# Two expert lists ordered by expert index, with 70 tiles a list instead of 71

**Profile.** How to read it: one execution, slowest core, us unless ns; L and a number is a source line. 1 busy time by engine, 2 the same in 40 slices (tenths; PEclk the granted TensorE clock), 3 DMA queues, 4 the chain that set the end, 5 groups by cost and what they waited for, 6 DMA issues and landing times. The chain is left out here.

```text
span 1029.2 us, 23280 instructions
## 1 busy us (share of the span) xinstructions
PE 853.9 (83%) x6326; PEld 560.7 (54%) x6326; DVE 722.3 (70%) x1891; ACT 647.2 (63%) x1306; POOL 610.0 (59%) x635
## 2 busy tenths in 40 slices
PE   2169999989889889789889899863199999899996
PEld 1024445434435434334344443342199999899996
DVE  2157888798698698598788778852466777576764
ACT  3358698677677777767768756721065566556653
POOL 2303375358668658747857857677554555465554
PEclk9669999999999999999999999975599999999999
DMA  5863303404404404402411420251454343333331
GB/s 168 204 136 82 83 22 83 103 27 116 126 22 121 126 22 121 128 23 73 121 56 50 130 69 32 72 172 56 124 131 125 104 110 89 97 103 110 97 110 34
DMA packets 82127, 97.14 MB, mean 94 GB/s; under 512 B 14639, under 2 KB 65466, under 8 KB 82000
## 3 DMA queue, kind: packets, MB, share of 16 engines
q1 hardware_dynamic: 70512, 71.66, 27.6%
q0 software_dynamic: 10048, 22.18, 6.7%
q10 hardware_dynamic: 1440, 1.78, 0.6%
HBM read 40.90 MB, written 25.98 MB: 65 GB/s over the span
## 5 line engine op out<-in xcount | busy, mean ns | idle before, releaser
L648 DVE SCALAR_TENSOR_TENSOR probs<-ps_s,cap 128x1024 f32<-128x1024 f32 x256 | 304.3, 1214 | 70.6 <-PE ps_s L413 46.6
L499 ACT ACTIVATE probs<-probs 128x1024 f32<-128x1024 f32 x256 | 262.5, 1052 | 69.7 <-DVE probs L648 68.5
L1157 ACT ACTIVATE hidT<-ps_h,b_now 128x128 f32<-128x128 f32 x568 | 162.3, 369 | 111.8 <-PE ps_h L1117 70.7
L413 PE MATMUL ps_s<-q_stack,k_stack 128*128 128x512 f32 x512 | 168.1, 445 | 49.8 <-DMA k_stack<-ctx_n 28.5
L896 POOL TENSOR_TENSOR ctx_n<-ctx_n,prod 128x512 f32<-128x512 f32 x112 | 145.1, 1295 | 44.6 <-DVE prod L670 40.1
L1117 PE MATMUL ps_h<-xT,w_now 128*128 128x128 f32 x1136 | 151.8, 277 | 3.8 <-DVE xT L1176 3.8
L1127 PE MATMUL ps_y<-probs,hidT 128*128 x1136 | 151.2, 276 | 0.1
L1117 PEld LDWEIGHTS ps_h<-xT,w_now 128*128 128x128 f32 x1136 | 139.8, 194 | 4.0 <-DVE xT L1176 4.0
L423 PE MATMUL ps_c<-probs,v_sb 128*32 128x512 f32 x1024 | 141.3, 625 | 0.5 <-ACT ctx_sb L505 0.5
L432 PE MATMUL ps_d<-probs,place 128*32 128x512 f32 x1024 | 135.2, 600 | 7.1 <-ACT den_sb L511 7.1
L1127 PEld LDWEIGHTS ps_y<-probs,hidT 128*128 128x128 f32 x1136 | 138.7, 193 | 0.7 <-issue 0.6
(11 more groups left out here) (136 smaller groups left out, 1034.8 us busy)
## 6 DMA issues: line engine op xcount, KB each, us to landing
q_stack<-part SPq DMA_DIRECT2D x128, 128.0 KB
k_stack<-part SPq DMA_DIRECT2D x112, 128.0 KB
rows<-sorted_scratch SPq DMA_DIRECT2D x71, 129.0 KB, 2.1
rows<-sorted_scratch SPq DMA_DIRECT2D x71, 65.0 KB, 1.9
rows<-mid_scratch SPq DMA_DIRECT2D x71, 64.0 KB, 2.2
x_in<-x_dram SPq DMA_DIRECT2D x8, 512.0 KB, 4.0
x_res<-x_dram SPq DMA_DIRECT2D x8, 512.0 KB, 5.1
xy<-adjT_dram SPq DMA_DIRECT2D x6, 512.0 KB, 4.1
```

The lines of the kernel that those rows point to most:

```text
L413: last = pe.matmul(ps_s[hp][:, n, :], k_stack[par][:, h, j * P:(j + 1) * P], q_stack[par][:, h, half * NQ:(half + 1) * NQ], start=True, st ...
L499: act.activation(buf, buf, ACT.Exp).then_inc(probs_ready, 1)
L648: dve.scalar_tensor_tensor(out=probs[:, u % RING, 2 * hp:2 * hp + 2, :], in0=ps_s[hp][:, :, :], scalar=-CLIP, in1=c, op0=ALU.max, op1=ALU. ...
L1157: act.activation(hidT[:, n % 2, m, :], ps_h[n % 2][m // 2][:, m % 2 * P:m % 2 * P + P], ACT.Gelu, bias=b1_now[:, n % 4, m:m + 1]).then_inc ...
```

**Old kernel.**

- median time: 1027.8 us
- the profiled execution's own time: 1031.25 us
- its span: 1029.2 us
- PE busy: 853.9 us (83%)
- DVE busy: 722.3 us (70%)
- ACT busy: 647.2 us (63%)
- POOL busy: 610.0 us (59%)
- mean granted TensorE clock: 0.937 of full speed

**Reference program.**

```python
x = x + _L0_gnn_ref(_layernorm(x, axis=-1), adj, ...)
x = x + _L0_ffn_ref(_layernorm(x, axis=-1), ...)

def _L0_ffn_ref(x, Wg, bg, W1, b1, W2, b2):
    xf = x.reshape(-1, D)                          # 8192 tokens of 128
    gate_logits = xf @ Wg + bg                     # 8 experts
    top_w, top_i = jax.lax.top_k(gate_logits, 2)
    top_w = jax.nn.softmax(top_w, axis=-1)
    w_dense = jnp.sum(jax.nn.one_hot(top_i, E) * top_w[..., None], axis=1)
    out = jnp.zeros_like(xf)
    for e in range(E):
        h = jax.nn.gelu(xf @ W1[e] + b1[e], approximate=False)   # 512 hidden
        out = out + w_dense[:, e:e + 1] * (h @ W2[e] + b2[e])
    return out.reshape(B, L, D)
```

**Modification.** The first list now holds each token under that of its two experts with the lower index, and the second list under the other one. The lower index is never 7 and the higher never 0, so a list has at most seven experts with rows, and TP goes from 71 to 70. VectorE takes the smaller and the larger of the two indices and two flags that say whether the best expert is the lower or the higher one. The weights are 1 and e = exp(second logit - first logit), each over 1 + e; with the flags, max(e, flag) puts the 1 or the e into each list. That is four small operations more in `choose` and three in `entries`, and a chained step more in the former.

```diff
--- before.py
+++ after.py
@@ -39,7 +39,7 @@
 K_PARTS = (0, 0, 1, 1)
 RG = 12
 CAP = B * N + P
-TP = B * N // P + EX - 1
+TP = B * N // P + EX - 2
 NT = 2 * TP
 PASS_TILES = EX * CAP // P + EX - 1
 PAD = 1 << 17
@@ -102,7 +102,9 @@
         rs_x, rs_g, rs_y = (sb(n, [P, T]) for n in ("rs_x", "rs_g", "rs_y"))
         off_x, off_g, off_y = (sb(n, [P, T]) for n in ("off_x", "off_g", "off_y"))
         logit, top, topi = sb("logit", [P, T, EX]), sb("top", [P, T, 8]), sb("topi", [P, T, 8], U32)
-        topf = sb("topf", [P, T, 2])
+        topf, expert_f = sb("topf", [P, T, 2]), sb("expert_f", [P, T, 2])
+        low_is = [sb(f"low_is{k}", [P, T]) for k in range(2)]
+        part_w, weight_w = [sb(f"part_w{k}", [P, T]) for k in range(2)], sb("weight_w", [P, T])
         gap, egap = sb("gap", [P, T]), sb("egap", [P, T])
 
         hot = sb("hot", [P, T + 1, 2 * EX], BF16)
@@ -717,19 +719,27 @@
                 step(dve.tensor_copy(topf[:, :, :], topi[:, :, 0:2]))
                 if has(b, 1):
                     dve.wait_ge(slots_ready, b)
+                for k, lower_or_higher in enumerate((ALU.min, ALU.max)):
+                    ins = dve.tensor_tensor(expert_f[:, :, k], topf[:, :, 0], topf[:, :, 1], lower_or_higher)
+                for k, order in enumerate((ALU.is_lt, ALU.is_gt)):
+                    ins = dve.tensor_tensor(low_is[k][:, :], topf[:, :, 0], topf[:, :, 1], order)
+                step(ins)
                 for k in range(2):
                     ins = dve.tensor_tensor(hot[:, 0:T, k * EX:(k + 1) * EX],
                                             iota_e[:, :].unsqueeze(1).to_broadcast([P, T, EX]),
-                                            topf[:, :, k:k + 1].to_broadcast([P, T, EX]), ALU.is_equal)
+                                            expert_f[:, :, k:k + 1].to_broadcast([P, T, EX]), ALU.is_equal)
                 ins.then_inc(hot_ready, 1)
 
             def entries(b, par):
 
                 first_w, second_w = xy[par][:, :, D + 1], xy[par][:, :, 2 * D + 2]
                 dve.wait_ge(egap_ready, b + 1)
-                step(dve.tensor_scalar(second_w, egap[:, :], 1.0, None, ALU.add))
-                step(dve.reciprocal(first_w, second_w))
-                dve.tensor_tensor(second_w, egap[:, :], first_w, ALU.mult)
+                for k in range(2):
+                    dve.tensor_tensor(part_w[k][:, :], egap[:, :], low_is[k][:, :], ALU.max)
+                step(dve.tensor_scalar(weight_w[:, :], egap[:, :], 1.0, None, ALU.add))
+                step(dve.reciprocal(weight_w[:, :], weight_w[:, :]))
+                dve.tensor_tensor(first_w, part_w[0][:, :], weight_w[:, :], ALU.mult)
+                dve.tensor_tensor(second_w, part_w[1][:, :], weight_w[:, :], ALU.mult)
                 dve.tensor_copy(xy[par][:, :, 2 * D + 3].bitcast(I32), token_no[:, bass.ds(b * T, T)])\
                     .then_inc(listing_ready, 1)
 
@@ -993,7 +1003,7 @@
                                    bounds_check=PASS_TILES * P - 1, oob_is_err=False)
 
 
-DVE_STEPS = 2 * 13
+DVE_STEPS = 2 * 14
 POOL_STEPS = 2 * 13
 
 
```

**Effect.** Run time stayed within half a per cent, up by 0.31%.

The changed kernel is slower: 1034.91 us in the median of 22 runs against 1030.98 us for the kernel before in 22 runs beside them, ratio 1.0031 with a 95% interval of 1.0017 to 1.0046, that is +3.2 us (+1.7 to +4.7). The ratio is taken over all executions and is not that of the two medians, 1.0038. Its executions lie wide apart, 1029.26 to 1038.86 us.

A forecast was written before the change was run, and what follows sets the result against it. TensorE was taken to set the expert part's pace, with VectorE's added work on the path in steady batches. About +3.9 us against -3.8 us, with some delays perhaps absorbed by TensorE, gave 1027.2 us, range 1025.0 to 1029.8 us.

The forecast's parts named there:

- The tile's price: Expert part, both passes: one tile less in each of two lists, at 1.90 us each, gives 3.8 us back.
- The step that left the wait between the passes as it was: Expert part: the wait between the two passes was claimed to stay unchanged, with no time charged.
- The delay behind the choice: Choice of experts: four small VectorE operations, one chained, add about 0.48 us per batch on the path TensorE waits for.
- TensorE's wait of 1.09 us: Steady batches, behind the one-hot comparison: TensorE waits 1.09 us for VectorE, so the added operations were claimed on the path.
- those 2.9 us: Attention part: six batches with their choice inside another batch's attention, 6 x 0.48 = 2.9 us slower.
- The weights: Three more VectorE operations, 0.27 us, charged a fifth to a half: 0.3 to 0.8 us over six batches.
- the last batch: Last batch's choice, on the chain into the expert part: the added operations cost 0.5 us.
- The way to slower: Steady batches: more VectorE work under GpSimd's additions, 1.1 us each instead of 0.5 us, 1031 us; slower: chance 0.18.

**Why the prediction was wrong.**

The forecast was no change worth measuring, 1027.2 us within 1025.0 to 1029.8 us, against 1027.8 us before; measured was +3.2 us (ratio 1.0031, 1.0017 to 1.0046), slower by more than 0.2%. On the 1027.8 us that the forecast started from, that is 1031.0 us.

**The main cause.** Four small VectorE operations with a chained step delay TensorE by up to 0.46 us behind each choice of experts, and in that stretch, where TensorE already stood waiting, the granted clock then often falls from 2.4 to 1.2 GHz for 3.4 or 6.8 us. With the seven added operations alone (four at the choice, three for the weights), their results unused and 71 tiles, the kernel was 4.5 us slower (ratio 1.0043); with filler products for TensorE in that gap the changed kernel's mean clock went from 0.927 to 0.934 and its time from +0.30% to +0.07%, while the same filler gave the kernel before nothing (ratio 0.9994).

**The tile's price held.** Two tiles at 1.90 us each were to give 3.8 us. With 70 tiles alone the kernel was 4.7 us faster (3.0 to 6.4), with a tile still every 1.9 us. The step that left the wait between the passes as it was seems to have missed: TensorE waited 5.0 us there in the mean of four traces with 70 tiles and 3.7 us in four with 71, so some 1.2 us of the gain may be lost again.

**The delay behind the choice held, as a length.** Forecast were 0.48 us for each of six batches; at full clock the unit grew from 7.22 to 7.68 us in batch 3, 0.46 us, and by 0.43 and 0.34 us in batches 2 and 4. Six times 0.46 is 2.8 us, an estimate at the upper end. The place was off by one step: TensorE's wait of 1.09 us, on which the forecast read the delay, stayed 1.09 us, and the wait before it grew from 0.46 to 0.90 us.

**The price was incomplete: this is the step that failed.** The forecast took those 2.9 us as the whole cost in the steady batches and said nothing of TensorE's clock. Where the clock fell, the two units took 14.8 us instead of 12.9, so the batch paid 1.9 us, of which 1.4 us are the clock's. The changed kernel spent 152 us at half clock in the mean of 22 executions, before spent 134 us in the mean of 23: 18 us more. Across the executions of one kernel without filler, each microsecond at half clock goes with 0.20 to 0.26 us of time, which makes 4 to 5 us of those 18, an estimate. The Trainium skill, page "TensorE: Matmul & The Clock Gate", section "Terms", puts the penalty at the throttled time times (1 - K/N), K/N being the granted share of the clock, here one half. By that the estimate would be 9 us here, and the runs show about half of it. In the two units behind the choice TensorE was busy for 11.48 of 14.81 us, so a part of the longer products falls into time in which it would have waited anyway.

**The weights were overpriced, the last batch was not.** Three more operations for the weights were to cost 0.3 to 0.8 us; where the clock held, the unit that holds them took 5.71 us and the next one 3.81 us, before and after. The last batch was to pay 0.5 us: from the difference of its two best logits to its slots it took 2.66 us before and 3.13 us after, +0.47. Ahead of that, VectorE began the search for the indices 0.35 us sooner behind the logits (1.07 us instead of 1.43 us, in all five traces with the operations against the three without; why isn't known), so that the way from the logits to the slots grew by only 0.12 us, from 5.30 to 5.42. The choice of the last batch but one, at the attention part's end, has no term in the forecast.

**The way to slower was the wrong one.** It had more of VectorE's work caught under GpSimd's additions, and its figure of 1031 us is what was measured, but by luck. The same stall was there before and after, once on the one-hot comparisons (1.44 us for two), once on the minimum and maximum (1.33 us for two; 0.25 us in the last batch, where no addition of GpSimd stands beside them), and its length didn't grow. The Trainium skill says on the page "GPSIMD Engine Reference", section "1. Specifications", that GpSimd's SBUF interfaces are shared with VectorE and contend with VectorE instructions that have two SBUF inputs; by that both pairs are open to it, and the trace agrees.

**The sum.** -3.8 (tiles) + 2.8 (delay) + 1.2 (longer wait between the passes, by the traces) + 2.6 (clock behind the choice, as far as the filler won it back) = +2.8 us, against +3.2 measured. The last two terms are the ones that the forecast lacked; the 2.6 is known to +- 1.9 us, and the 1.2 was only read off. With the 4 to 5 us from the time at half clock in place of the 2.6, the sum is +4 to +5 us, at the upper end of the measured +1.7 to +4.7 us.

**What stays open.** The full reordering with 71 tiles cost 7.5 us and its operations alone 4.5 us. The intervals overlap, so whether the reordered lists cost anything themselves isn't shown. They cost nothing in the attention part, where five batches took 406.9 and 406.7 us. In the expert part one candidate stands in the traces: around the restart of the second pass the clock stood at half for 6.8 us with reordered lists, with 71 tiles too, and for 3.4 us with the operations alone, and the first six tiles took 14.0 and 12.9 us. These are single executions, and it wasn't tried.

**What to carry to other kernels.**

Where TensorE already waits in a stretch, a delay of half a microsecond is to be priced with the granted clock of that stretch and not only by its length: look whether the clock holds there, and add what the same products take at half clock (here 1.4 us for a delay of 0.46). Work on VectorE is cheap where TensorE sets the pace (three operations cost nothing two units later) and dear right behind a chain that TensorE waits for. And a profile of one execution shows one draw of the clock: compare the mean clock of many executions before a difference of a few microseconds is explained from two traces.

**What the runs showed of the hardware that was not expected.**

- The same changed kernel had spans of 1035.9 and 1026.9 us in its two profiled executions. In the first the clock fell behind four choices (24 us at half clock in their units), in the second behind one (6.8 us). The Trainium skill, page "TensorE: Matmul & The Clock Gate", section "What's actually happening", says that the clock's behaviour varies from run to run for one kernel; these traces agree.
- More work made the changed kernel faster, by 2.6 +- 1.9 us: 1.6 us of repeated products per batch in a gap of TensorE, and 16 us less at half clock.
- A fall of the clock behind the choice began within 0.2 us of TensorE's restart behind the lengthened wait of 0.8 to 0.9 us in three of four batches, 0.9 us into its work behind the next wait in the fourth, and reached into the next unit, which had no delay of its own: 5.71 us at full clock, 6.78 us at a granted clock of 0.68.
- One tile less in a pass moved a pause of 1.2 to 1.6 us (0.9 to 1.6 with the tile) in GpSimd's issue from the last scatter but one to the last, on which the next pass waits.
